# An 8-expert stage: the turn of the routing weights, the kept input, and the split of the hidden rows

### What does this kernel compute?

```python
xn = layernorm(x) * ln_gamma + ln_beta
abel_out = gelu(xn @ abel_w + abel_b)
logits = xn @ moe_gate_w + moe_gate_b
topw, topi = top_k(logits, 2); topw = softmax(topw)
w_dense = sum(one_hot(topi, 8) * topw[..., None], axis=-2)
h = gelu(einsum('bsd,edh->ebsh', xn, ew1) + eb1)        # 8 experts, 256 hidden
eo = einsum('ebsh,ehd->ebsd', h, ew2) + eb2
moe_out = einsum('ebsd,bse->bsd', eo, w_dense)          # then three rotations
gate = sigmoid(concat([abel_out, moe_out]) @ gc_w + gc_b)
out = x_in + abel_out * (1 - gate) + moe_out * gate
```

### What was edited?

The turn of the routing weights moves from slot 14 to slot 15 on TensorE, behind the output product of expert 5. ScalarE's copy of the input moves from slot 15 to slot 13 (in the last chunk it stood in slot 12). The high part of a split expert is one ScalarE operation over both halves (128x1024) where it was two, and the low part one VectorE operation; the semaphores count experts where they counted halves. The diff:

```diff
--- before.py
+++ after.py
@@ -61,9 +61,9 @@
 LAG0 = 2
 AT0 = dict(
 
-    rot=8, first_abel_mm=2, turn=6, logits=10, w_turn=14,
-
-    first_abel=5, normed=4, keep=7, gate=9, pair=12, abel=13, w_kept=15, keep_input=15,
+    rot=8, first_abel_mm=2, turn=6, logits=10, w_turn=15,
+
+    first_abel=5, normed=4, keep=7, gate=9, pair=12, abel=13, w_kept=15, keep_input=13,
 
     moments=0, dots_abel=2, first_bias=4, dots_moe=8, difference=8, low=7, mix=10, route_pair=10, route_weights=12)
 
@@ -817,7 +817,6 @@
     tiles = "p (t d) -> p t d"
 
     hid_done, gelu_done, hi_done, lo_done = s("hid_done"), s("gelu_done"), s("hi_done"), s("lo_done")
-    SPLITS = len(SPLIT) * HC
     out_done = s("out_done")
     wide_loaded = [s(f"wide_loaded_{e}") for e in range(E0)]
     weighted_done, moe_added = s("weighted_done"), s("moe_added")
@@ -866,7 +865,7 @@
                 wait(pe, weighted_done, n - 1)
                 if e in SPLIT:
                     i = HC * SPLIT.index(e)
-                    pe.wait_ge(lo_done, SPLITS * (base + c) + i + HC)
+                    pe.wait_ge(lo_done, len(SPLIT) * (base + c) + i // HC + 1)
                     k = 0
                     for j in range(HC):
                         for w, v in ((chip.ew2_hi, chip.hid_hi), (chip.ew2_hi, chip.hid_lo),
@@ -950,12 +949,11 @@
                                          bias=chip.cols[:, COL["eb1"]][:, u:u + 1]).then_inc(gelu_done, 1)
 
             def high_parts(c, e):
+                i = HC * SPLIT.index(e)
                 wait(act, out_done, E0 * (base + c) + e - 7)
-                for j in range(HC):
-                    u = HC * e + j
-                    i = HC * SPLIT.index(e) + j
-                    act.wait_ge(gelu_done, U0 * (base + c) + u + 1)
-                    nc.scalar.activation(chip.hid_hi[:, i, :], hid[:, u % 8, :], ACT.Copy).then_inc(hi_done, 1)
+                act.wait_ge(gelu_done, U0 * (base + c) + HC * e + HC)
+                nc.scalar.activation(chip.hid_hi[:, i:i + HC, :], hid[:, HC * (e % 4):HC * (e % 4) + HC, :],
+                                     ACT.Copy).then_inc(hi_done, 1)
 
             def keep_input(c, p):
 
@@ -984,7 +982,7 @@
                 if slot == AT0["gate"] and known(c) != 0:
                     gate_step(c - 1)
                 f, n, q = coming(front, ahead, c, p)
-                if slot == AT0["keep_input"] - (3 if known(c) == NCH - 1 else 0):
+                if slot == AT0["keep_input"]:
                     keep_input(c, p)
                 if f is front:
                     if slot == AT0["normed"]:
@@ -1050,11 +1048,10 @@
 
             def low(c, e):
 
-                for j in range(HC):
-                    i = HC * SPLIT.index(e) + j
-                    dve.wait_ge(hi_done, SPLITS * (base + c) + i + 1)
-                    nc.vector.tensor_tensor(chip.hid_lo[:, i, :], hid[:, (HC * e + j) % 8, :],
-                                            chip.hid_hi[:, i, :].bitcast(F32), ALU.subtract).then_inc(lo_done, 1)
+                i = HC * SPLIT.index(e)
+                dve.wait_ge(hi_done, len(SPLIT) * (base + c) + i // HC + 1)
+                nc.vector.tensor_tensor(chip.hid_lo[:, i:i + HC, :], hid[:, HC * (e % 4):HC * (e % 4) + HC, :],
+                                        chip.hid_hi[:, i:i + HC, :].bitcast(F32), ALU.subtract).then_inc(lo_done, 1)
 
             def gate_dots(c, p, k):
 
```

### Where does the old version spend its time?

One profiled execution on the slowest core, in us unless ns is written; L12 is line 12 of the kernel. 1 busy time (PEld: TensorE's weight loads), 2 busy tenths in 40 slices (PEclk: granted clock), 3 DMA queues, 4 the chain that ended last, 5 costly groups with the idle time before them and its releaser, 6 DMA issues. The chain is left out here.

```text
span 932.9 us, 15245 instructions
## 1 busy us (share of the span) xinstructions
PE 839.1 (90%) x3931; PEld 628.8 (67%) x3931; DVE 724.7 (78%) x2379; ACT 493.6 (53%) x885; POOL 162.9 (17%) x269
## 2 busy tenths in 40 slices
PE   3789999999996785999999999699999658899998
PEld 3777767676764664777666767487777328677776
DVE  4877888889886896688889889777776785677673
ACT  1227777787763452877777776133333447233333
POOL 3610121212002343012121010001010434010100
PEclk9899999999997898999999999899999999899999
DMA  8002222222120000222221122000000000000001
GB/s 260 26 29 65 91 92 91 91 91 59 56 68 3 1 1 6 86 92 92 91 91 52 46 83 92 1 0 1 0 0 1 0 0 1 1 13 12 22 11 34
DMA packets 25616, 43.18 MB, mean 46 GB/s; under 512 B 2721, under 2 KB 7265, under 8 KB 25314
## 3 DMA queue, kind: packets, MB, share of 16 engines
q1 hardware_dynamic: 25570, 42.64, 14.0%
HBM read 40.20 MB, written 2.36 MB: 46 GB/s over the span
## 5 line engine op out<-in xcount | busy, mean ns | idle before, releaser
L949 ACT ACTIVATE room<-bank,cols 128x512 f32<-128x512 f32 x256 | 170.4, 683 | 84.0 <-PE bank L860 83.3
L1272 ACT ACTIVATE hid_hi<-bank 128x512 fp32r<-128x512 f32 x128 | 75.2, 598 | 116.5 <-PE bank L1215 116.5
L1300 DVE SCALAR_TENSOR_TENSOR hid_lo<-bank,hid_hi 128x512 fp32r<-128x512 f32 x128 | 86.7, 687 | 63.0 <-ACT hid_hi L1272 63.0
L1022 DVE SCALAR_TENSOR_TENSOR room<-bank,cols,room 128x512 f32<-128x512 f32 x128 | 95.4, 745 | 49.0 <-PE bank L874 44.8
L860 PE MATMUL bank<-xt_hi,ew_hi 128*128 128x512 f32 x256 | 127.0, 496 | 1.7 <-PEq L1383 1.1
L881 PE MATMUL bank<-room,ew 128*128 128x512 f32 x256 | 120.3, 592 | 0.0
L493 POOL TENSOR_SCALAR powed<-moments 128x4 f32<-128x4 f32 x48 | 9.7, 202 | 627.1 <-DVE moments L481 627.1
L860 PE MATMUL bank<-xt_lo,ew_hi 128*128 128x512 f32 x256 | 102.3, 399 | 0.0
L860 PE MATMUL bank<-xt_hi,ew_lo 128*128 128x512 f32 x256 | 101.5, 397 | 0.0
L1056 DVE TENSOR_TENSOR hid_lo<-room,hid_hi 128x512 fp32r<-128x512 f32 x128 | 82.2, 683 | 8.0 <-ACT hid_hi L958 8.0
L1033 DVE TENSOR_TENSOR room<-room 128x512 f32<-128x512 f32 x112 | 76.3, 681 | 0.2
(11 more groups left out here) (234 smaller groups left out, 1723.8 us busy)
## 6 DMA issues: line engine op xcount, KB each, us to landing
room<-w_rows_dram SPq DMA_DIRECT2D x128, 256.0 KB, 5.1
out<-x SPq DMA_DIRECT2D x8, 256.0 KB, 2.3
room<-in_ew SPq DMA_DIRECT2D x1, 1024.0 KB
ew<-in_ew SPq DMA_DIRECT2D x1, 1024.0 KB, 4.6
room<-in_w SPq DMA_DIRECT2D x2, 512.0 KB
mats<-in_mats SPq DMA_DIRECT2D x1, 596.0 KB, 5.1
rows<-in_rows SPq DMA_DIRECT2D x1, 340.5 KB, 3.5
w_rows_dram<-w_rows SPq DMA_DIRECT2D x16, 16.0 KB
```

The source lines that it names most:

```text
L949: nc.scalar.activation(hid[:, u % 8, :], chip.bank[H[u % 4]][:], ACT.Gelu, bias=chip.cols[:, COL["eb1"]][:, u:u + 1]).then_inc(gelu_done, 1)
L1022: nc.vector.scalar_tensor_tensor(out=weighted[:, e % WEIGHTED, :] if e else moe[:, p, :], in0=chip.bank[OUT[e % 2]][:], scalar=chip.cols[: ...
L1272: nc.scalar.activation(chip.hid_hi[:, u, :], chip.bank[H[u % 4]][:], ACT.Relu).then_inc(hi_done, 1)
L1300: nc.vector.scalar_tensor_tensor(out=chip.hid_lo[:, u, :], in0=chip.bank[H[u % 4]][:], scalar=0.0, in1=chip.hid_hi[:, u, :].bitcast(F32), ...
```

### How fast was the old version?

| | |
|---|---|
| time before, median of 3 | 936.12 us (936.06 to 936.51) |
| the profiled execution: its time, its span | 934.62 us, 932.9 us |
| TensorE busy (PE), share of the span | 839.1 us, 90% |
| VectorE busy (DVE) | 724.7 us, 78% |
| ScalarE busy (ACT) | 493.6 us, 53% |
| high part of half an expert, L958, 128 times | 622 ns mean |
| low part of half an expert, L1056, 128 times | 683 ns mean |

### What was predicted before the run?

TensorE was taken to bound the 8-expert stage; removing its wait (3.1 to 4.5 us) and VectorE's 0.56 us idle, with small savings, gave 3.8 to 5.2 us off 936.12: 931.6 us predicted, between 929.9 and 934.4 us.

### Did it help?

Faster: a run takes 0.77% less time than it did.

The kernel after takes 929.24 us (median of 6 runs, 927.2 to 931.3) against 936.32 us for the kernel before (6 runs, 935.37 to 937.7): 7.1 us less, a ratio of 0.9923 with a 95% interval of 0.9903 to 0.9942. The profiled execution took 928.07 us, with a span of 926.3 us (before 932.9 us).

A forecast was written before the change was run, and what follows sets the result against it.

The forecast's parts named there:

- What bounds the stage: 8-expert stage: TensorE bounds, busy 26.92 us of a 27.3 us chunk (VectorE 23.69 us), with one wait per chunk.
- The price of the wait: Turn of the routing weights, waiting for VectorE: about 0.38 us in each of 12 chunks; credited 3.1 to 4.5 us.
- The gap that was to stay: Part of the weights' turn's wait may be an operand-kind switch that stays; credit lowered to 0.26 to 0.38 us a chunk.
- The end of the second run of the stage: VectorE idles 0.56 us there for expert 5's output product, behind turn L757; the change removes that idle time.
- The joined operations: Joined low parts spare VectorE perhaps 0.07 us per 1.29 us pair, felt only at the stage's two ends; joined high part costs the same.
- The kept input: On ScalarE (1.64 us): delays a chunk's last gelus about 0.5 us, frees ScalarE before the kept rows; nothing of TensorE hangs on it.
- The way to slower: Four short turns at TensorE's loop jump: if each of six jumps bared 1.1 us, about 938.4 us; slower given 0.07.

### Why was the prediction right in its cause and too small in its size?

**Main cause.** In each chunk of 512 tokens TensorE stood still until VectorE had the routing weights of the next chunk ready for the turn. With the turn moved one slot later and nothing else changed, the kernel took 929.10 us against 936.24 us, the same ratio (0.9924) as the full change (0.9923); with only that move taken back out of the full change it took 935.26 us. A chunk of the loop fell from 26.90 or about 27.15 us to 26.36 us.

**What bounds the stage: right, but for a second wait told below.** The prediction took TensorE as the bound, with one wait a chunk. It called the chunk 27.3 us long, which was only the length of the window that it had read; the chunks took 26.90 or about 27.15 us. That figure entered no sum. After the change the trace shows TensorE busy in all 26.36 us of a chunk and no wait in the loop. The six matmuls of expert 5's output product now run while VectorE finishes the weights.

**The price of the wait: this is the step that failed.** The prediction took 0.38 us a chunk from the idle time that the trace prints, and even lowered it to between 0.26 and 0.38 us, for a gap at the switch of operand kind that would stay. The wait cost 0.54 us. These are the last hidden matmuls before the turn at 167.50 us in the kernel before:

```profile
166.49 0.40 PE L860 MATMUL bank<-xt_lo,ew_hi 128*128 128x512 f32 x1
...
166.73 0.39 PE L860 MATMUL bank<-xt_hi,ew_lo 128*128 128x512 f32 x1
```

A matmul over 512 columns is printed with 0.39 us, but its neighbours start 0.23 us apart, so the printed idle time begins 0.16 us after the place at which the next instruction could have started. From the start of the last hidden matmul to the turn it took 0.77 us before and the step between unwaited neighbours is 0.23 us, as the later turn then showed: 0.77 - 0.23 = 0.54 us. Over twelve chunks that is 6.5 us where the prediction had 3.1 to 4.5 us.

The gap that was to stay had been read from the turn L757 in the last chunk, whose next matmul starts 0.63 us behind it. The trace of the kernel before shows another reason for those 0.63 us, though it prints no wait there:

```profile
581.33 1.28 DVE L1056 TENSOR_TENSOR hid_lo<-room,hid_hi 128x512 fp32r<-128x512 f32 x2
...
582.76 0.47 PE L874 MATMUL bank<-hid_hi,ew_hi 128*128 128x512 f32 x1
```

The product starts 0.15 us after VectorE ends its low part, at 582.61 us; in the kernel after the same product, which is printed as waiting, starts 0.14 us after its low part. So it waited for its operand and not for a switch of operand kind. Where the operands were ready, the first matmul behind four turns of the routing weights or of the normalized rows starts 0.35 us after the first of them. Nor is a price hidden in that first matmul: at 167.50 us the turns start 0.11 us apart, and from the last of them to the second matmul of the product it is 0.34 us, one step of 0.11 and one of 0.23 us. The loop gave back the whole 0.54 us.

The Trainium skill says the same of the printed ends: its page Perfetto Trace Analysis, section Tensor Engine Instruction (MATMUL, LD_WEIGHTS), states that the profiler estimates TensorE's end times from the size of the instruction and does not observe them. The traces here agree, since durations of 0.39 us stand in rows that start 0.23 us apart. Its page TensorE: Matmul & The Clock Gate, in Step-by-step: what each phase is for, explains that the drain of one matmul overlaps the next, so that back to back only the streaming counts; it gives 216 ns for 512 columns, and the measured step here, which is the one that counts for this kernel, is 233 ns.

**A second wait, missed.** In five of the loop's chunks before, the turn of the normalized rows came late as well and made the chunk about 27.15 instead of 26.9 us, 1.2 us in all. The prediction had read one window of the stage, one without it. Before, in such a chunk, the chain was this (GpSimd, then ScalarE, then TensorE, start and duration in us):

```profile
122.70 0.67 POOL L505 TENSOR_SCALAR minus_mean<-moments 128x4 f32<-128x4 f32 x1
123.45 0.52 POOL L508 TENSOR_TENSOR norm_shift<-minus_mean,r_std 128x4 f32<-128x4 f32 x1
124.20 1.65 ACT L536 ACTIVATE xs<-x,norm_shift,r_std 128x128 f32 x4 [0.69 <-POOL norm_shift L508]
...
125.50 0.40 PE L860 MATMUL bank<-xt_hi,ew_lo 128*128 128x512 f32 x1
...
125.90 0.66 PE L549 MATMUL bank<-ident,xs 128*128 128x128 f32 x4
```

ScalarE waited 0.69 us for GpSimd, and TensorE took 0.40 us to this turn where an unwaited one takes 0.23 us; the four turns then took 0.41 us to the next matmul where they otherwise take 0.35 us. Together that is 0.23 us, and five chunks make the 1.2 us. In the kernel after the same two GpSimd operations take 0.19 and 0.20 us:

```profile
120.42 0.19 POOL L505 TENSOR_SCALAR minus_mean<-moments 128x4 f32<-128x4 f32 x1
120.69 0.20 POOL L508 TENSOR_TENSOR norm_shift<-minus_mean,r_std 128x4 f32<-128x4 f32 x1
122.20 1.64 ACT L536 ACTIVATE xs<-x,norm_shift,r_std 128x128 f32 x4
```

The late turns went wholly with the turn of the weights moved alone, and wholly with the joined operations alone; with the kept input moved alone three stayed. With the turn of the weights moved alone, two chunks still had GpSimd operations of 0.67 and 0.52 us, but in the first of them they began 3.43 us ahead of TensorE's turn instead of 3.20 us, and the rows were ready 0.29 us before it. So it hangs on how the engines fall against each other in time, and no single part of the change owns it. 6.5 and 1.2 us make 7.7 us, beside the 7.8 us measured over twelve chunks.

**The end of the second run of the stage: wrong.** The prediction credited 0.56 us, because VectorE was idle so long for expert 5's output product, which stood behind a turn on TensorE. After the change that product does stand ahead of the turn, and VectorE's idle time is still 0.57 us. The timeline of that place after:

```profile
575.21 1.22 DVE L1053 TENSOR_TENSOR hid_lo<-room,hid_hi 128x1024 fp32r<-128x1024 f32 x1
...
576.57 0.47 PE L873 MATMUL bank<-hid_hi,ew_hi 128*128 128x512 f32 x1 [0.33 <-DVE hid_lo L1053]
...
578.05 0.60 PE L757 MATMUL bank<-ident,chosen 128*128 128x128 f32 x4
578.25 0.75 DVE L1020 SCALAR_TENSOR_TENSOR room<-bank,cols,room 128x512 f32<-128x512 f32 x1 [0.57 <-PE bank L873]
```

The product needs the low part of expert 5, which VectorE itself ended only at 576.43 us. Before, the turn filled that time; now TensorE waits 0.33 us for it. VectorE is waiting for a product that waited for VectorE, and the turn between them had cost nothing: from the end of that low part to the weighing L1020 it is 1.82 us, and before, with the turn ahead of the product, it was 1.83 us (582.61 to 584.44 us).

**The joined operations: size right, place wrong.** The prediction put a joined low part at 0.07 us, which is what it shows (1.22 against 1.29 us), held the joined high part to cost the same as two (it takes 1.06 against 1.14 us), and said that they would be felt only at the two ends of the stage. In the kernel before they are felt in each chunk, since the low parts of experts 3 and 5 lie on VectorE's way to the weights: joined alone, the operations shorten a 26.90 us chunk by 0.14 us. Once the turn stands later nothing waits for that, and they bring hardly anything more (316.32 against 316.56 us over twelve chunks).

**The kept input: right.** It was held to be off TensorE's path. Moved alone, it left the kernel at 936.16 against 936.24 us.

**The way to slower: did not come.** The prediction feared that the short turns, now at the very end of the loop's body, would lay bare the jump of TensorE's loop at 1.1 us a jump, a price for which it gave no row. (Six times 1.1 us on top of its 931.6 us makes 938.2 us, not its 938.4 us.) The first matmul of the next chunk follows the turn after 0.35 us, and all chunks take 26.36 us, those behind a jump like those without.

In sum the prediction had 4.5 us off and the kernel gave 7.1 us; the range ended at 929.9 us, 0.7 us above the median measured. The wait that was sized too small and the second wait outweigh the 0.56 us that was credited at the end of the stage and did not come.

### What carries over to other kernels?

Price a wait of TensorE from start to start: the step across the wait less the step between unwaited neighbours, not the idle time that is printed, which leaves out the part of the last matmul that would have been overlapped. When one in-order engine waits for a short result in the middle of its list, look first for ready work of the same engine to put ahead of it; one slot was worth more here than all the shortening of the work it waited for. Before crediting idle time of another engine that waits on the moved work, follow that work's own operands back: if they come from the waiting engine, nothing is freed.

### What did the runs show of the hardware that was not expected?

**One kernel's time spreads with TensorE's clock, outside the changed stage.** The kernel before took from 932.67 us, at a mean granted clock of 0.975, to 940.25 us, at 0.965, in 30 runs on one chip. The kernel after lay in two groups in its six runs, 927.2 to 928.07 us at 0.972 and 930.4 to 931.3 us at 0.966 to 0.969. In the 8-expert stage's loop the granted clock is 1.00 in every window read. It is lower in the attention stage, which the change does not touch (a mean of 0.90 over the first attention stage before, 0.89 after). The end of the first attention stage in two windows of 7.29 us that close with the turn of the weights (its length, then the busy time and number of instructions of TensorE, its weight loads, VectorE, ScalarE and GpSimd, then the granted clock, the DMA share and GB/s), first before, then after:

```profile
353.60:360.89 7.29, 3.34 (x24) 2.75 (x24) 6.83 (x20) 2.77 (x4) 1.42 (x2) 1.00 0.00 0
360.89:368.18 7.29, 4.10 (x32) 3.73 (x33) 4.06 (x25) 0.78 (x2) 1.05 (x1) 0.95 0.00 0
...
351.29:358.58 7.29, 3.88 (x22) 3.49 (x23) 5.03 (x14) 2.77 (x4) 1.15 (x1) 0.81 0.00 0
358.58:365.87 7.29, 4.56 (x25) 4.07 (x25) 3.47 (x23) 0.78 (x2) 1.05 (x1) 0.72 0.00 0
```

A mean of 0.72 is a stretch spent partly at 2.4 and partly at 1.2 GHz. The same matmuls, first before, then after:

```profile
361.34 1.06 PE L649 MATMUL bank<-mats,xt 128*128 128x8 f32 x8 [1.97 <-DVE xt_lo L591]
362.26 1.14 PE L1428 MATMUL bank<-room 128*128 128x128 f32 x8
...
356.48 1.88 PE L649 MATMUL bank<-mats,xt 128*128 128x8 f32 x8 [1.97 <-DVE xt_lo L591]
358.21 2.06 PE L1425 MATMUL bank<-room 128*128 128x128 f32 x8
```

From the first group to the second it is 0.92 us before and 1.73 us after. From the end of the stage ahead (282.82 us before, 278.40 us after) to the turn of the weights that closes this one (368.18 and 365.87 us) the stretch took 85.36 us before and 87.47 us after. So 2.1 us of the 7.8 us gained in the loops was given back in that one profiled pair, outside the code that was changed. All of it was lost at the end: up to VectorE's split of the rows (L591, at 360.60 and 355.74 us) the kernel after was 0.4 us quicker, and from there to the turn it took 10.13 us against 7.58 us.

The traces of the other kernels show the same work in the same place:

| kernel | from the split L591 to the turn, us | mean granted clock |
|---|---|---|
| before | 7.58 | 0.95 |
| turn in slot 15 alone | 7.59 | 0.95 |
| after, with the turn back in slot 14 | 9.07 | 0.66 |
| after | 10.13 | 0.66 |
| joined operations alone | 11.05 | 0.53 |
| kept input in slot 13 alone | 11.05 | 0.52 |

In the 12 us ahead of the split the six traces agree in TensorE's busy time to 0.02 us in each stretch of 4 us (3.03, 1.63 and 1.79 us before), all at a clock of 1.00. From the split to the turn VectorE is busy for 4.34 or 4.35 us in all six and ScalarE for 0.78 us, while TensorE's busy time rises from 4.10 us in the first row to 7.57 us in the last, as the clock falls. So the 3.5 us between those rows are the clock's and not the edits'. The table does not say how the clock and the time go together row by row: two rows share a mean of 0.66 and differ by 1.1 us. What sets the moment at which the clock falls is not shown. This is why the gain is better read from the chunks than from one pair of spans.

**Small GpSimd operations took three times as long in some chunks.** The same 128x4 operation took 0.67 us before in one chunk and 0.19 us after, at another moment of VectorE's work. The Trainium skill, GPSIMD Engine Reference, section Key points, says that GpSimd shares its SBUF interfaces with VectorE and contends with VectorE instructions that have two SBUF inputs. The traces fit this: the operations of 0.67 and 0.52 us (122.70 and 123.45 us) ran beside VectorE's addition L1033 at 122.64 us and its low part L1056 at 123.23 us, which read two tiles of SBUF, and those of 0.19 and 0.20 us (120.42 and 120.69 us) beside a weighing L1020 at 120.33 us, which reads one tile and a bank. The trace agrees most plainly in one operation, GpSimd's keep_shift (L515), before and then after:

```profile
150.52 1.27 DVE L1056 TENSOR_TENSOR hid_lo<-room,hid_hi 128x512 fp32r<-128x512 f32 x2
150.61 0.64 POOL L515 TENSOR_SCALAR keep_shift<-mean_r 128x4 f32<-128x4 f32 x1
...
121.59 1.21 DVE L1053 TENSOR_TENSOR hid_lo<-room,hid_hi 128x1024 fp32r<-128x1024 f32 x1
121.68 1.17 POOL L515 TENSOR_SCALAR keep_shift<-mean_r 128x4 f32<-128x4 f32 x1
```

In each of the six traces, wherever it starts 0.09 or 0.10 us behind a low part, it ends about 0.05 us behind that VectorE instruction: it takes 0.64 us beside half a low part and 1.17 or 1.18 us beside a joined one, and 0.19 or 0.20 us beside a weighing or an idle VectorE. With the two operations joined and nothing else changed it went from 0.64 to 1.17 us. So joining two VectorE operations nearly doubled what a small GpSimd operation beside them cost. Nothing on the way of TensorE hung on it here. That the two SBUF inputs are the reason, and not another trait of these instructions, stays argued.
